# The middle stage of a two-layer block: its work issued as single pieces in four fixed lists, its router constants made in turns two to five

### What is the reference?

```python
yn = (y - mean) * rsqrt(var + LN_EPS)                 # per head of 64 channels
x  = x + ga * ((yn * ln_w + ln_b) @ W_o)              # x1
h  = layernorm(x) * (1 + cb) + sb
x  = x + gb * (h @ (W + lora).T + b)                  # x2
h  = layernorm(x) * (1 + ca1) + sa1
def step(W, inp):                                     # one step for each of 2048 positions
    xt, vt = inp
    yt = xt @ W.T
    return W - eta * scale * ((yt - vt).T @ xt), yt
x  = x + ga1 * scan(step, W0, (h, v))                 # x3, v = h @ Wv.T + bv
h  = layernorm(x) * (1 + cb1) + sb1                   # h4
logits = h @ Wg + bg                                  # 8 experts, the best 2 are picked,
# a token's place in its expert's list is a running count over all tokens before it
```

### What does the change do?

The chains are split into single pieces, each one instruction or a few that belong together, and each with the waits that it needs by itself. Each engine issues its pieces in a list of its own, turn after turn; the number beside a piece is how many turns its tile is behind. The router's constants are made by POOL in turn 1 and by DVE in turns 1 to 4 (counted from 0), and PE waits for them at the first batch of the router in place of ahead of the first tile. The arithmetic, the tiles and the router's batches stay.

```diff
+def in_turn(order, tiles):          # is in the file before, used by the stage ahead
+    for i in range(tiles + max(lag for _, lag in order)):
+        for work, lag in order:
+            if 0 <= i - lag < tiles:
+                work(i - lag)
 # POOL
-            pool.memset(ones[:, :], 1.0)
-            pool.memset(zero[:, :], 0.0)
-            pool.iota(eighti[:, :, :], pattern=[[0, G], [-1, E]], base=E, channel_multiplier=0)
...
-            unrolled_pipeline(in_order(heads, ffn, value, route, send), TILES, S)
+            def constants(t):
+                if t == 1:
+                    pool.memset(ones[:, :], 1.0)
...
+            in_turn([(x2b_of, 5), (rstd1_of, 3), (vh_of, 1), (rh_of, 1), (ve2_of, 6), (rstd2_of, 6), (send, 7),
+                     (xb_of, 0), (x1b_of, 1), (ve0_of, 1), (ve1_of, 2), (rstd0_of, 1), (constants, 0)], TILES)
 # DVE, one of its pieces in full
+            def x1_of(t):
+                dve.wait_ge(*D("t1", t))
+                dve.wait_ge(*PL("xb", t))
+                dve.tensor_tensor(x1[t % S][:, :], t1[:, :], xb[:, :], ALU.add).then_inc(D["x1"], 1)
...
-            dve.wait_ge(prepared, 2)
-            then(dve.tensor_copy(eight[:, :, :], eighti[:, :, :]))
...
-            unrolled_pipeline(in_order(heads, ffn, value, masked, train, route, pick, settle), TILES, S)
+            def constants(t):
+                if t == 1:
+                    then(dve.tensor_copy(masks[:, 0, :], m.earlier[:, :]))
+                    then(dve.tensor_copy(masks[:, 1, :], m.later[:, :]))
+                if t == 2:
+                    dve.wait_ge(prepared, 2)
+                    then(dve.tensor_copy(eight[:, :, :], eighti[:, :, :]))
...
+            in_turn([(x1_of, 1), (stats0_of, 1), (aggr0_of, 1), (stats1_of, 2), (aggr1_of, 2), (t3_of, 5), (p_of, 3),
+                     (logits_of, 6), (inverse_of, 3), (x3_of, 5), (pick, 6), (diff_of, 4), (s2_of, 0), (xhat_of, 1),
+                     (xm1_of, 2), (h_of, 2), (stats2_of, 5), (aggr2_of, 5), (yn_of, 0), (settle, 6), (xm2_of, 5),
+                     (h4_of, 5), (t2_of, 1), (x2_of, 1), (t1_of, 0), (constants, 0)], TILES)
 # ACT
-            unrolled_pipeline(in_order(heads, ffn, value, inverse, train, route, settle), TILES, S)
+            in_turn([(power2_of, 4), (es_of, 5), (h2T_of, 2), (inverse2_of, 4), (power3_of, 4), (ynT_of, 1),
+                     (inverse3_of, 4), (h3T_of, 3), (power4_of, 4), (power5_of, 4), (h4T_of, 6), (w_of, 5),
+                     (inverse4_of, 4), (power1_of, 3), (inverse5_of, 4), (sq_of, 0), (settle, 6),
+                     (inverse1_of, 3)], TILES)
 # PE
-            pe.wait_ge(constants, 15)
-            unrolled_pipeline(in_order(heads, ffn, value, gram, inverse, train, route, settle), TILES, S)
+            def settle(t):
...
+                if T == 0:
+                    pe.wait_ge(made, 16)
+                pe.wait_ge(*KD("oh1", T))
...
+            in_turn([(settle, 6), (update1_of, 3), (square2_of, 3), (err_of, 4), (square3_of, 3), (h2T_of, 1),
+                     (y_of, 4), (h3T_of, 2), (update2_of, 3), (f_of, 1), (ynT_of, 0), (square4_of, 3),
+                     (update3_of, 3), (z_of, 0), (h4T_of, 5), (square5_of, 3), (update4_of, 3), (dw_of, 4),
+                     (gram_of, 2), (logits_of, 5), (update5_of, 3), (square1_of, 2), (xw_of, 3)], TILES)
```

More of the change, by code:

```diff
@@ L1311, in ffn_and_training @@
         ended = sb("c_ended", [P, E, B])
-        prepared, cleared, constants = sem("b_prepared"), sem("b_cleared"), sem("b_constants")
+        prepared, cleared, made = sem("b_prepared"), sem("b_cleared"), sem("b_made")
         x3_out = [sem(f"b_x3_out{s}") for s in range(S)]
[L1315 to L1337, removed]
+        D = Signals(sem, "b_dve", a="s2 yn t1 x1 st0 ag0", b="xhat t2 x2 st1 ag1", c="xm1 h p t0", d="diff t3 x3",
+                    e="st2 ag2 xm2 h4 lgd")
+        PL = Signals(sem, "b_pool", a="xb vh rh", b="x1b ve0 rs0", c="ve1 rs1", d="x2b", e="ve2 rs2")
+        A = Signals(sem, "b_act", a="sq ynTa", b="h2Ta", c="h3Ta pw1 i1 pw2 i2 pw3 i3", d="pw4 pw5 i4 i5 es",
+                    e="w h4Ta")
+        TE = Signals(sem, "b_pe", a="ynT z h2T f", b="h3T g sq1 up1 sq2 sq3", c="up2 sq4 up3 sq5 up4 up5 xw err y",
+                    d="dw h4T", e="lg")
         KD = Steps(sem("pick_dve"), "best0 eq0 rank0 first0 oh0 rest best1 eq1 rank1 first1 oh1 gap den gate0 gate1 "
@@ L1420, in per_turn, with send @@
                 return 2 if last >= TILES - 9 else 1
-            def send(t, slot, turn):
-                yield 8
+            def send(t):
                 if t == batch_of[0][2]:
@@ L1429, in send, with xb_of @@
                         send_tile(u)
-            def heads(t, slot, turn):
-                yield 2
+            def xb_of(t):
                 if t:
[L1434 to L1469, removed]
-            unrolled_pipeline(in_order(heads, ffn, value, route, send), TILES, S)
+                    pool.wait_ge(*D("x1", t - 1))
@@ new lines, in xb_of, with vh_of, rh_of @@
+                pool.tensor_tensor(xb[:, :], at(m.x, t), m.wob[:, :], ALU.add).then_inc(PL["xb"], 1)
+            def vh_of(t):
+                pool.wait_ge(*D("s2", t))
+                pool.tensor_tensor(vh[:, :], s2[:, :], m.head_eps[:, :], ALU.add).then_inc(PL["vh"], 1)
+            def rh_of(t):
+                if t:
+                    pool.wait_ge(*D("yn", t - 1))
+                pool.wait_ge(*PL("vh", t))
+                pool.tensor_tensor(rh[:, :], vh[:, :], m.half[:, :], ALU.pow).then_inc(PL["rh"], 1)
@@ new lines, in x1b_of, with x2b_of, ve0_of @@
+            def x1b_of(t):
+                pool.wait_ge(*D("x1", t))
+                pool.tensor_tensor(x1b[:, :], x1[t % S][:, :], m.bf[:, :], ALU.add).then_inc(PL["x1b"], 1)
+            def x2b_of(t):
+                pool.wait_ge(*D("xm1", t))
+                pool.tensor_tensor(x2[t % S][:, :], x2[t % S][:, :], m.bvg[:, :], ALU.add).then_inc(PL["x2b"], 1)
+            def ve0_of(t):
+                pool.wait_ge(*D("ag0", t))
+                pool.tensor_tensor(ve[0][:, :], mv[0][:, 1:2], m.eps[:, :], ALU.add).then_inc(PL["ve0"], 1)
@@ new lines, in rstd0_of, with ve1_of, rstd1_of @@
+            def rstd0_of(t):
+                if t:
+                    pool.wait_ge(*D("xhat", t - 1))
+                pool.wait_ge(*PL("ve0", t))
+                pool.tensor_tensor(rstd[0][:, :], ve[0][:, :], m.half[:, 0:1], ALU.pow).then_inc(PL["rs0"], 1)
+            def ve1_of(t):
+                pool.wait_ge(*D("ag1", t))
+                pool.tensor_tensor(ve[1][:, :], mv[1][:, 1:2], m.eps[:, :], ALU.add).then_inc(PL["ve1"], 1)
+            def rstd1_of(t):
+                if t:
+                    pool.wait_ge(*D("h", t - 1))
+                pool.wait_ge(*PL("ve1", t))
+                pool.tensor_tensor(rstd[1][:, :], ve[1][:, :], m.half[:, 0:1], ALU.pow).then_inc(PL["rs1"], 1)
@@ new lines, in ve2_of, with rstd2_of @@
+            def ve2_of(t):
+                pool.wait_ge(*D("ag2", t))
+                pool.tensor_tensor(ve[2][:, :], mv[2][:, 1:2], m.eps[:, :], ALU.add).then_inc(PL["ve2"], 1)
+            def rstd2_of(t):
+                if t:
+                    pool.wait_ge(*D("h4", t - 1))
+                pool.wait_ge(*PL("ve2", t))
+                pool.tensor_tensor(rstd[2][:, :], ve[2][:, :], m.half[:, 0:1], ALU.pow).then_inc(PL["rs2"], 1)
+            def constants(t):
+                if t == 1:
+                    pool.memset(ones[:, :], 1.0)
+                    pool.memset(zero[:, :], 0.0)
+                    pool.iota(eighti[:, :, :], pattern=[[0, G], [-1, E]], base=E, channel_multiplier=0)
+                    pool.iota(tokens[:, :], pattern=[[STEPS, TILES]], base=0, channel_multiplier=1)
+                    pool.iota(basei[:, :, :], pattern=[[BATCH * SEGMENT, TOPK], [LISTED, E]], base=0, channel_multiplier=0)
+                    pool.iota(placei[:, :, :], pattern=[[0, E], [ROWS, B]], base=0, channel_multiplier=1)
+                    pool.iota(firsti[:, :, :], pattern=[[LISTED, E], [ROWS, B]], base=0, channel_multiplier=1)
+                    pool.iota(emptyi[:, :, :], pattern=[[0, E * B // 2], [P, 2]], base=NOBODY, channel_multiplier=1)
+                    pool.memset(nobody[:, :, :], 0.0).then_inc(prepared, 1)
+                    pool.wait_ge(prepared, 1)
+                    pool.iota(nobody[:, :, TOKEN:TOKEN + 1].bitcast(I32), pattern=[[P, SPARE // P], [0, 1]], base=TOKENS,
+                              channel_multiplier=1)\
+                        .then_inc(prepared, 1)
@@ L1503, in norm @@
[L1503 to L1512, removed]
@@ new lines, in yn_of, with t1_of @@
+            def yn_of(t):
+                if t:
+                    dve.wait_ge(*TE("ynT", t - 1))
+                dve.wait_ge(*PL("rh", t))
+                dve.scalar_tensor_tensor(heads_of(yn[:, :]), spread(rh[:, :], HEAD), HEAD ** 0.5, heads_of(at(m.y, t)),
+                                         ALU.mult, ALU.mult).then_inc(D["yn"], 1)
```

(237 more changed lines are left out.)

284 lines of the change are left out of this document (84 added, 200 removed).

### What did one profiled run look like?

One profiled execution on the slowest core, in us unless ns is written; L12 is line 12 of the kernel. 1 busy time (PEld: TensorE's weight loads), 2 busy tenths in 40 slices (PEclk: granted clock), 3 DMA queues, 4 the chain that ended last, 5 costly groups with the idle time before them and its releaser, 6 DMA issues. The chain is left out here.

```text
span 1384.2 us, 34736 instructions
## 1 busy us (share of the span) xinstructions
PE 1204.3 (87%) x13103; PEld 1095.5 (79%) x13103; DVE 937.6 (68%) x2658; ACT 690.0 (50%) x2096; POOL 739.5 (53%) x1006
## 2 busy tenths in 40 slices
PE   4889999999956888798888885399999999999995
PEld 3678888888735777687777774399999999999995
DVE  4477777777635788778788764456676666767663
ACT  1356776776632555455455442245454454555551
POOL 1355545555424445566566654544756656575652
PEclk9899999999956999999999996599999999999998
DMA  7410000000030010011011010123443433434222
GB/s 182 79 33 4 3 3 3 4 3 3 4 94 2 20 24 22 18 25 24 16 24 24 16 24 20 54 67 77 81 104 77 82 76 81 103 53 106 47 47 23
DMA packets 77620, 60.69 MB, mean 44 GB/s; under 512 B 37355, under 2 KB 71695, under 8 KB 77455
## 3 DMA queue, kind: packets, MB, share of 16 engines
q1 hardware_dynamic: 55118, 36.93, 10.3%
q0 software_dynamic: 19968, 21.14, 9.4%
q10 hardware_dynamic: 2368, 0.40, 0.2%
HBM read 38.44 MB, written 19.99 MB: 42 GB/s over the span
## 5 line engine op out<-in xcount | busy, mean ns | idle before, releaser
L2157 ACT ACTIVATE d_hid<-banks,expert_b 128x246 f32<-128x246 f32 x320 | 131.7, 463 | 205.0 <-PE banks L2188 200.6
L2026 POOL DMA_INDIRECT out<-x_stream,d_who x80 | 130.1, 1627 | 147.9 <-DVE x_stream L2114 122.9
L2086 DVE TENSOR_TENSOR d_hid_lower<-d_hid,d_hid_upper 128x492 fp32r<-128x492 f32 x160 | 102.7, 670 | 127.4 <-ACT d_hid_upper L2149 127.4
L2188 PE MATMUL banks<-d_xg_upper,d_w_upper 128*128 128x246 f32 x640 | 180.9, 283 | 8.7 <-DVE d_xg_lower L2077 5.2
L2206 PE MATMUL banks<-d_w_upper,d_hid_upper 128*123 128x256 f32 x640 | 182.5, 285 | 0.0
L2188 PE MATMUL banks<-d_xg_lower,d_w_upper 128*128 128x246 f32 x640 | 180.5, 282 | 0.0
L2188 PE MATMUL banks<-d_xg_upper,d_w_lower 128*128 128x246 f32 x640 | 180.2, 282 | 0.0
L2206 PE MATMUL banks<-d_w_lower,d_hid_upper 128*123 128x256 f32 x640 | 179.6, 281 | 0.0
L2206 PE MATMUL banks<-d_w_upper,d_hid_lower 128*123 128x256 f32 x640 | 179.6, 281 | 0.0
L609 POOL TENSOR_TENSOR a_xf<-a_xf,a_hT 128x256 f32<-128x256 f32 x128 | 87.8, 708 | 86.8 <-DVE a_xf L688 86.8
L2188 PEld LDWEIGHTS banks<-d_xg_upper,d_w_upper 128*128 128x128 f32 x640 | 123.1, 192 | 10.5 <-issue 6.7
(11 more groups left out here) (293 smaller groups left out, 3287.2 us busy)
## 6 DMA issues: line engine op xcount, KB each, us to landing
expert_w<-in_L_ffn_W SPq DMA_DIRECT2D x16, 1024.0 KB, 5.4
x_stream<-in_L_attn_query SPq DMA_DIRECT2D x64, 64.0 KB, 2.2
out<-b_x SPq DMA_DIRECT2D x64, 64.0 KB, 4.4
normed<-y_stream SPq DMA_DIRECT2D x64, 64.0 KB
y_stream<-in_L_wmod SPq DMA_DIRECT2D x1, 1536.0 KB, 10.0
d_who<-lists,get POOLq DMA_INDIRECT x80, 2.8
x_stream<-normed,d_who POOLq DMA_INDIRECT x80, 2.8
out<-x_stream,d_who POOLq DMA_INDIRECT x80, 3.8
```

The lines of the kernel that those rows point to most:

```text
L2026: pool.indirect_dma_start(out=out[:, :], out_offset=bass.IndirectOffsetOnAxis(ap=token_of(m, n, i), axis=0), in_=res[n % 2][:, i, :], in_o ...
L2086: dve.tensor_tensor(hs[slot % 2][1][:, fs, :], hid[:, fs, :], hs[slot % 2][0][:, fs, :], ALU.subtract).then_inc(HD[f"lower{j}"], 1)
L2157: act.activation(hid[:, f, :], m.bank[1 + j][:, (f % 2) * GROUP:(f % 2 + 1) * GROUP], ACT.Gelu_apprx_tanh, bias=m.b1[s][:, f:f + 1]).then_ ...
L2188: last = pe.matmul(m.bank[1 + f // 2][:, (f % 2) * GROUP:(f % 2 + 1) * GROUP], w1[w][:, k, f * P:(f + 1) * P], xg[slot % 2][x][:, k * GROU ...
```

### How long did it take before?

| | |
|---|---|
| median of 3 runs | 1384.7 us (1382.93 to 1385.44) |
| profiled execution, its own time | 1386.0 us |
| its span in the trace | 1384.2 us |
| PE busy in the span | 1204.3 us, 87% |
| DVE busy | 937.6 us, 68% |
| POOL busy | 739.5 us, 53% |
| ACT busy | 690.0 us, 50% |
| first instruction of the stage (POOL's first constant) | 402.03 us |
| first row turn of the expert layer on PE that the chain of waits shows | 882.87 us |

### What happened to the run time?

Run time went down by 1.6%.

The kernel after took 1362.56 us (median of 4 runs, 1361.47 to 1364.56) against 1385.07 us before (1382.93 to 1386.97): a ratio of 0.984, 95% interval 0.9821 to 0.9859. The profiled execution has a span of 1362.8 us.

The account below looks back on a forecast made before the run. PE was taken to bound the full turn, with 1.3 us idle in it. 18 us from full turns and 4 us from the constants, none from router batches, made 22 us less: 1363 us, range 1348 to 1377.

Parts of the forecast that it names:

- A little over half of the idle 1.3 us of a turn: Full turns without the router: 12.0 us falls to 11.3, 0.7 us for each of about 26 turns, 18 us gained.
- The ceiling of 1.3 us: Full turn: PE busy 10.7 of 12.0 us, so the change can take at most the idle 1.3 us.
- The constants' move: Beginning of the stage: DVE's first sum stops waiting, 6.6 us; DVE's 4.6 us of constants return in the fill; 4 us gained.
- The router's batches don't change: Router batches: PE has the counts first and still waits for DVE's picks, 3.54 us before; no change counted.
- The other side: In-order lists: one late piece holds back all behind it, 12.3 us a turn, about 1390 us; chance of slower 0.09.

### Why the prediction came out right, and where its sum was wrong

The main cause of the gain: in a full turn PE no longer runs out of work while DVE finishes the normalized tile. Before, the tile's transpose was PE's first piece of the turn's feed-forward part, and PE waited 1.14 us for it in every turn of 12.0 us. In the new lists PE does more of other tiles' work first, among it two squarings and the product of the error; the wait is gone, and a turn takes 11.38 us. The 24 full turns make 14.3 of the 23.1 us by which the stage is shorter. Two runs show it from either side: in the old order, the tile made one place sooner on DVE cut the wait to 0.81 us, the turn to 11.82 and the time by 6.1 us; in the new lists, that one transpose put first in PE's turn brought back a wait of 1.16 us, a turn of 12.46 us and 1393.7 us. What isn't shown is how much the old order would have gained from that transpose's new place alone.

The point forecast, 1363 us against 1362.56 measured, is closer than its sum deserved.

- **A little over half of the idle 1.3 us of a turn is won, 0.7 us in 26 turns, 18 us.** Near in size, 0.60 us in 24 turns, 14.3 us, and right that PE's wait for the normalized tile is what goes. But the reason given, that DVE came late to the tile because it did its parts in the order of the steps and would now do it as soon as it could, isn't what happened: DVE finishes the tile 5.8 us behind the product it is made from, where it was 3.7, and PE fills that time with 6.7 us of other work, where it had 2.65. The ceiling of 1.3 us was taken from PE's busy time, which isn't a fixed amount: the same matmuls show 10.7 us of a turn before and 10.96 after.
- **The constants' move gains 4 us at the beginning.** Wrong: this is the step of the sum that failed. It took the turns of the fill as the same in both kernels, but for a little work of DVE's in four of them. The move alone, in the old order, gave a ratio of 0.9997 (0.9984 to 1.0009): 6.6 us were won at the first tile and all but 1.7 us lost five turns later. And the new lists make the fill longer whatever is done with the constants: with the constants at the beginning and the new lists, the first tile's router scores (logits) still came 4.8 us later than before, and the time was 1363.4 us. One turn of the fill takes 15.8 us against 10.7. In it PE's list, laid out for a full pipeline, has the first tile's chain of squarings ahead of a later tile's products, and PE's granted clock is 0.56 of full, against 0.84 in the same turn before. This is read from the list and the traces; how much of the longer fill is the order's and how much the clock's isn't shown.
- **The router's batches don't change.** Wrong: the three turns that pick 8 tiles take 6.2 us less, 1.8 us of that as full turns. PE's wait for the picks went from 3.54 to about 2.4 us in each of the three. The traces of the other runs bear it out: 48.0 to 50.5 us for the three turns in all three kernels with the new lists, 53.6 to 56.4 in all four with the old order.
- **Nothing was reckoned for the last tiles.** They take 7.3 us less, some 2.4 us of that as four turns at 0.6 us. In the other traces it is the same: 38.3 to 40.0 us with the new lists, even with the transpose put first, and 44.1 to 46.4 with the old order. The traces show PE opening the last tile's training step ahead of the batch's counts and not behind them, so the step doesn't wait for the picks. That this is the cause is read from the traces; no run tests it, nor a cause for the batches of 8.
- **The other side, one late piece holding back all behind it at 12.3 us a turn, 1390 us.** It didn't come, but the run with one transpose moved (12.46 us, 1393.7 us) shows that such a turn costs about what was said.

So the point forecast came out close by luck: a start that was put 8.7 us too well (a gain of 4 us, a loss of 4.7) and full turns put 3.7 us too well were balanced by 13.5 us of batches and last tiles that weren't in the sum, with 1 us over.

### What carries over to other kernels?

In a pipeline of engines that each work in order, look in a full turn for the instruction on the busiest engine that waits, and follow its producer back to what that engine itself gave out: here one product of PE's, five of DVE's pieces from it to the normalized tile, and 1.14 us of nothing to do. Then either shorten that chain or, worth more here, give the busy engine other tiles' work in between, even if the chain itself gets longer for it; two instructions a turn made faster off that chain were worth nothing. Reckon the fill, the batches and the last tiles as stretches of their own: a list that suits the full turns can cost as much in the fill as work moved out of its way was worth.

### What did the runs show of the hardware?

**A neighbour on POOL doubles a two-operand piece of DVE.** The router's normalized tile (128x256, two tensors in SBUF) took 0.94 us in a full turn before, where POOL began an add of 128x256 0.07 us ahead of it, and 0.48 us after, where POOL had no such add running; after, it is the sum x3 that runs beside such an add, and it takes 0.95 us in place of 0.42. The timelines, first before, then after:

```profile
616.14 0.72 POOL L1462 TENSOR_TENSOR b_x<-b_x,bvg 128x256 f32<-128x256 f32 x1
616.21 0.94 DVE L1568 SCALAR_TENSOR_TENSOR y_stream<-b_xm,b_rstd,mod 128x256 f32<-128x256 f32 x1 [0.71 <-POOL b_rstd L1469]
```

```profile
595.55 0.73 POOL L1415 TENSOR_TENSOR b_x<-b_x,bvg 128x256 f32<-128x256 f32 x1
595.62 0.95 DVE L1599 TENSOR_TENSOR b_x<-b_t,b_x 128x256 f32<-128x256 f32 x1
```

The Trainium skill has this in "SBUF — State Buffer", section "Who interferes with whom": a DVE instruction with two inputs in SBUF contends with a GpSimd instruction that reads SBUF, and the order of issue decides which of the two is held up. The trace agrees: POOL's add was first, and DVE's sum took 0.95 against 0.42 us. What it was worth here the run with two of POOL's adds moved shows: two pieces a turn 0.46 us shorter, a third 0.56 us longer, and no time gained (1387.4 us, a ratio of 1.0011 to before).

**The same wait costs more where the clock falls.** In the second batch of 8 tiles PE waits 2.39 us for DVE's picks both in the kernel after and in the kernel with the new lists and the constants at the beginning. In the kernel after the turn takes 17.6 us, in the other 15.0 us. The windows around that turn, each from 1.2 or 1.3 us ahead of PE's first count (PE's granted clock is the third column from the end), first of the kernel after, then of the other:

```profile
655.00:680.00 25.00, 23.39 (x133) 20.70 (x133) 16.98 (x53) 11.61 (x37) 13.32 (x21) 0.86 0.09 20
```

```profile
654.50:679.50 25.00, 22.95 (x145) 19.63 (x145) 19.31 (x59) 12.66 (x41) 15.87 (x26) 1.00 0.09 20
```

Behind the wait PE ran a part of the stretch at 1.2 GHz in the first and all of it at 2.4 GHz in the second, and 12 fewer matmul records fall into the same 25 us. The kernel after shows both by itself: its first batch, with a wait of 2.44 us and the clock at full behind it, has a turn of 15.0 us. A batch's turn can thus differ by 2.6 us without any change in the wait itself.
